# VectorE's router choice split in two, with comparison and mask issued behind the third expert chunk

### Which function is being tuned?

```python
def _L0_ffn_ref(x, w_router, b_router, w_experts, b_experts):
    gamma = jax.nn.softmax(jnp.einsum('btd,ed->bte', x, w_router) + b_router, axis=-1)
    _, expert_ids = jax.lax.top_k(gamma, N_ACTIVE)          # N_ACTIVE = 2 of 8
    mask = (expert_ids[..., None] == jnp.arange(N_EXPERTS)).any(axis=-2)
    y_all = jnp.einsum('btd,eod->bteo', x, w_experts) + b_experts
    y = jnp.einsum('bte,bteo->bto', mask.astype(x.dtype), y_all)
    return y
...
h = _layernorm(x, axis=-1) * (1 + ca) + sa
x = x + ga * _L0_attn_ref(h, L0_attn_Wqkv, L0_attn_bqkv, L0_attn_r_sigma, L0_attn_Wproj, L0_attn_bproj)
h = _layernorm(x, axis=-1) * (1 + cb) + sb
x = x + gb * _L0_ffn_ref(h, L0_ffn_w_router, L0_ffn_b_router, L0_ffn_w_experts, L0_ffn_b_experts)
```

### Which lines change?

`choose(b)` ends with the indices of the two top experts. The comparison `eq` and the `mask` that follow become a function of their own, `mark(b)`. In a regular step `mark(k-2)` is called behind `experts(k-3, 2)` and ahead of `first_residual(k-1)`. In `last` and `tail` it is called directly behind `choose`, where both instructions stood before; in step 2, which has no sample k-3, they keep their place too. So the order changes in steps 3 to 14, twelve steps. Operations and semaphores are the same.

```diff
@@ -783,6 +783,8 @@
                 for t in range(NT):
                     i = v.max_index(topi[:, t, :], top[:, t, :], logit[:, t, :])
                 i.then_inc(topi_ok, 1)
+
+            def mark(b):
                 dve.wait_ge(topi_ok, b + 1)
                 v.tensor_tensor(eq[:, :, :, :], slot_e[:, :, :, :], topi[:, :, 0:2].unsqueeze(3).broadcast_to([P, NT, 2, NE]),
                                 ALU.is_equal).then_inc(eq_ok, 1)
@@ -836,6 +838,8 @@
                     choose(k - 2)
                 if has(k - 3):
                     experts(k - 3, 2)
+                if has(k - 2):
+                    mark(k - 2)
                 if has(k - 1):
                     first_residual(k - 1)
                 if has(k + 1):
@@ -863,6 +867,7 @@
                 b = NB - 1
                 experts(b - 3, 1)
                 choose(b - 2)
+                mark(b - 2)
                 experts(b - 3, 2)
                 first_residual(b - 1)
                 second_stats(b - 1)
@@ -871,6 +876,7 @@
                 experts(b - 3, 3)
                 experts(b - 2, 0)
                 choose(b - 1)
+                mark(b - 1)
                 split_h2(b - 1)
                 experts(b - 2, 1)
                 experts(b - 2, 2)
@@ -883,6 +889,7 @@
                 normalise(b)
                 experts(b - 1, 2)
                 choose(b)
+                mark(b)
                 experts(b - 1, 3)
                 experts(b, 0)
                 experts(b, 1)
```

### Where does the old version spend its time?

The page is one execution under the profiler, slowest core; times in us unless marked ns, Lnnn a source line. Parts: engine busy times, 40 slices in busy tenths (PEclk is TensorE's granted clock), DMA queues, the critical chain, the costliest instruction groups (busy, mean ns, idle before and its releaser), DMA issues.

```text
span 224.6 us, 8205 instructions
## 1 busy us (share of the span) xinstructions
PE 210.0 (93%) x3240; PEld 150.1 (67%) x3240; DVE 174.8 (78%) x610; ACT 163.5 (73%) x234; POOL 137.3 (61%) x204
## 2 busy tenths in 40 slices
PE   7986888899999999999999999999999999999993
PEld 7653444577776767777677767676776776766792
DVE  4775441868888897988897888979888988787884
ACT  5228688877786868798777878686978777777362
POOL 5455547474866757575849577675757594435183
PEclk9997899999999999999999999999999999999999
DMA  5562424332423333434333243324242323300001
GB/s 149 149 206 99 146 87 121 117 109 84 120 85 115 95 136 86 146 90 146 92 125 93 78 128 103 118 77 149 88 148 69 140 62 107 99 23 26 3 23 48
DMA packets 22472, 22.94 MB, mean 102 GB/s; under 512 B 2330, under 2 KB 20258, under 8 KB 22434
## 3 DMA queue, kind: packets, MB, share of 16 engines
q1 hardware_dynamic: 21962, 21.79, 30.6%
q10 hardware_dynamic: 472, 0.62, 0.8%
HBM read 6.65 MB, written 2.12 MB: 39 GB/s over the span
## 4 chain that ended last, share of the span: by engine, by line
PE 69%; DVE 18%; issue 4%; DMA 3%; ACT 2%; SPq 1%; POOL 1%; POOLq 0%; ACTq 0%
PE att_ps L981 25%; PE qkv_ps L1000 8%; PE scores L961 7%; DVE acc L708 5%; DVE eq L787 4%; PE qkv_ps L1119 3%; PE qkv_ps L1009 3%; DMA st<-norm_parts 3%; PE scores L913 2%; DVE topi L784 2%; PE mid_ps L1083 2%; DVE x_all L746 2%; ACT probs L495 2%; PE qkv_ps L1121 2%; PE qkv_ps L1120 2%
## 5 line engine op out<-in xcount | busy, mean ns | idle before, releaser
L495 ACT ACTIVATE probs<-scores 128x1024 f32<-128x1024 f32 x128 | 124.3, 1022 | 12.8 <-PE scores L961 7.7
L981 PE MATMUL att_ps<-probs,vpad 128*32 128x256 f32 x1024 | 69.1, 386 | 0.0
L981 PEld LDWEIGHTS att_ps<-probs,vpad 128*32 128x32 f32 x1024 | 31.4, 110 | 16.9 <-issue 1.0
L961 PE MATMUL scores<-st 32*128 32x256 f32 x512 | 37.7, 331 | 4.6 <-ACT probs L495 2.7
L368 POOL TENSOR_TENSOR ve<-stats,eps 128x2 f32<-128x2 f32 x32 | 6.2, 193 | 43.4 <-DVE stats L688 43.4
L961 PEld LDWEIGHTS scores<-st 32*128 32x128 f32 x512 | 23.3, 184 | 13.8 <-ACT probs L495 4.7
L708 DVE SCALAR_TENSOR_TENSOR acc<-ffn_ps,mask,acc 128x128 f32<-128x128 f32 x114 | 32.0, 342 | 0.2
L411 POOL TENSOR_TENSOR sq<-qkf 128x512 f32<-128x512 f32 x15 | 15.6, 1040 | 24.6 <-DVE qkf L714 24.6
L375 POOL TENSOR_SCALAR xn<-x_all,stats,rstd 128x128 f32<-128x128 f32 x30 | 25.5, 853 | 1.6
L708 DVE SCALAR_TENSOR_TENSOR acc<-qkv_ps,mask,acc 128x128 f32<-128x128 f32 x64 | 18.0, 344 | 9.5 <-PE qkv_ps L1121 9.5
L370 POOL TENSOR_TENSOR rstd<-ve,expo 128x2 f32<-128x2 f32 x32 | 22.6, 707 | 2.5
(11 more groups left out here) (170 smaller groups left out, 428.5 us busy)
## 6 DMA issues: line engine op xcount, KB each, us to landing
st<-hl SPq DMA_DIRECT2D x47, 256.0 KB
rb_all<-rb_rows SPq DMA_DIRECT2D x16, 192.0 KB, 3.2
out_dram<-x_all SPq DMA_DIRECT2D x16, 128.0 KB, 1.9
x_all<-in_L_attn_x_dram SPq DMA_DIRECT2D x13, 128.0 KB, 3.2
st<-norm_parts SPq DMA_DIRECT2D x60, 16.0 KB
we_sb<-in_L_ffn_w_experts_dram SPq DMA_DIRECT2D x1, 512.0 KB, 5.8
w_mod_sb<-in_L_wmod_dram SPq DMA_DIRECT2D x1, 256.0 KB, 5.1
st<-hl ACTq DMA_DIRECT2D x1, 256.0 KB
```

The costliest lines, as they stand in the source:

```text
L495: nc.scalar.activation(probs[:, g, 2 * half:2 * half + 2, :], scores[:, 2 * half:2 * half + 2, :], ACT.Exp, scale=two_sigma).then_inc((exp ...
L961: i = pe.matmul(scores[:, r, t * T:(t + 1) * T], st[rows, par, g, t * P:(t + 1) * P], st[rows, par, g, T:2 * T], start=True, stop=True)
L981: i = pe.matmul(att_ps[r * ROWS:(r + 1) * ROWS, 0:T], heads[:, g * ROWS:(g + 1) * ROWS], probs[:, g, r, t * T:(t + 1) * T], start=(g == 0 ...
```

### How long did it take before?

| | |
|---|---|
| median of 3 runs | 225.71 us (224.12 to 226.25) |
| the profiled execution's own time | 226.44 us |
| its span in the trace | 224.6 us |
| PE (TensorE) busy | 210.0 us, 93% |
| DVE (VectorE) busy | 174.8 us, 78% |
| ACT (ScalarE) busy | 163.5 us, 73% |
| POOL (GpSimd) busy | 137.3 us, 61% |
| chain that ended last, by engine | PE 69%, DVE 18%, issue 4%, DMA 3%, ACT 2% |
| of it, DVE lines | acc L708 5%, eq L787 4%, topi L784 2%, x_all L746 2% |

### What was predicted before the run?

TensorE, busy almost throughout, was taken to stop 0.27 us per regular step for the first residual, behind a chain on VectorE. Twelve steps at 0.2 us save 2.4 us, giving 223.3 us, 1.1% faster, range 222.2 to 224.8.

### Faster or slower?

Run time went down by 0.94%.

The changed kernel takes 223.31 us (median of 20 runs, 221.75 to 225.5) against 225.26 us (median of 20) for the kernel before: ratio 0.9906, 95% interval 0.988 to 0.9932. It is faster by 0.94%, some 2.1 us.

A forecast was written before the change was run, and what follows sets the result against it.

The forecast's parts named there:

- The comparison shrinks: VectorE's comparison in a regular step: 0.77 us beside GpSimd's low parts, 0.19 us with GpSimd idle, so 0.58 us is contention.
- Most of it is given back: VectorE ahead of the accumulations: idles some 0.35 us for chunk 2; the residual starts only about 0.2 us earlier per step.
- The larger of the chances, 0.51: Whole kernel: faster by over 1%, chance 0.51.
- the other one, 0.43: Whole kernel: time within 1% of the kernel before, chance 0.43.
- The room in TensorE's wait: TensorE before turning the mask: 0.2 us saving fits its 0.27 us wait; 3.2 us over twelve steps if all went.
- The way to the other side: Comparison stays 0.77 us or accumulations are held: 4.3 us lost, 230.0 us; slower by over 1% had chance 0.06.

### Why was the prediction right, and where it was off?

**The main cause.** In the kernel before, VectorE's comparison of the expert indices shares its time with a 1.30 us instruction of GpSimd and ends only with it, 0.77 us for work of 0.19 us. The comparison stands ahead of the first residual, and TensorE's transposition of the mask follows the residual at a constant 0.56 us (0.55 to 0.58 in every regular step of all six kernels). The change puts the comparison where GpSimd is idle, and every regular step, taken from one transposition of the mask to the next, gets shorter: from 12.23 us to 12.04, over twelve steps 2.19 us in the traces. The measured times give the same: a ratio of 0.9906 is 0.94% of 225.26 us, or 2.1 us. With GpSimd's instruction (the low parts of queries and keys) cut short to 16 of 256 tokens and nothing moved, the comparison took 0.19 us and the kernel was 1.3% faster than before; with GpSimd kept busy beside the new place it took 0.91 us and the kernel was 2.8% slower. That settles the contention.

**The comparison shrinks.** The prediction took 0.58 us off it by one late instance with GpSimd idle. Right: the median went from 0.76 to 0.18 us. The Trainium skill, SBUF — State Buffer, section "Who interferes with whom", says that a VectorE instruction with two SBUF inputs contends with a GpSimd instruction that reads SBUF, and that one with at most one SBUF input (outside some copy-like modes) does not. The traces agree: the comparison, whose two inputs are in SBUF, ended 0.05 us after GpSimd's instruction both in its old place (103.25 after 103.20) and in the new one with GpSimd kept busy (104.97 after 104.92), while there four accumulations with their products in PSUM took 1.13 us beside GpSimd (103.01 to 104.14), as long as without it.

**Most of it is given back.** The prediction put 0.35 us of waiting for the third expert chunk against the saving, because VectorE is done with the indices before TensorE is done with that chunk. The mechanism was right and the size a little short: 0.42 us of waiting appeared in front of the accumulations. From the logits to the accumulations it is 1.28 us (forecast 1.25) instead of 1.80, and behind them come 0.33 us of comparison and mask, ahead of the residual. In sum the residual starts 2.65 us after the logits instead of 2.83. Forecast was 0.2 us per step and 2.4 us in all; the twelve steps show 0.18 and 2.19. The larger of the chances, 0.51, stood on a gain of over 1%; the 0.94% measured falls under the other one, 0.43.

**What the saving is made of.** A second way to gain was not considered. The kernel in which the mask alone was moved left the comparison at 0.77 us and was still 0.5% faster (ratio 0.9951, 0.9919 to 0.9983), although 0.3% at most was expected of it: a mask that directly follows its comparison starts 0.80 us after it, an accumulation in its place 0.69 us after it. So 0.11 us per step is to be had by putting independent work between comparison and mask, with the contention left as it is. In the full change the two stand together again, 0.22 us apart, and that gain is not made. The two parts can't be added: with GpSimd's low parts cut short, and so the contention removed, the old order gave a step of 11.95 us and the new one 12.03. The new order by itself costs 0.08 us by these medians; what pays for it is the comparison's escape from GpSimd.

**The room in TensorE's wait.** The prediction read 0.27 us of listed idle time in front of the mask's transposition as the room for gain, 3.2 us in all at most, and expected the saving to fit into it. The runs bear that out. From the start of TensorE's last scores ahead of the transposition to the transposition it took 0.77 us before, 0.61 with only the mask moved, 0.54 with the change and 0.49 in the old order with short low parts; the steps of these four kernels were 12.23, 12.12, 12.04 and 11.95 us. So the gap shrank by 0.16, 0.23 and 0.28 us while the step gained 0.11, 0.19 and 0.28 us, and no kernel gained more than 3.03 us over the twelve steps. With the change 0.03 us of gap is left by the listed end of the scores. The transposition still starts 0.56 us after the residual, and the step still follows the time from the logits to the residual (2.83, 2.72, 2.64 and 2.54 us in the same four kernels, 3.35 us and a step of 12.75 with GpSimd kept busy). The page's chain, which now gives VectorE 3% for 18%, hides that, and so does the list of waits, in which a gap of 0.10 us no longer stands. What would bound the step if the residual came earlier still is not shown.

**The way to the other side** was a comparison that stays long in its new place, with 4.3 us of loss and 230.0 us. It did not come about, as GpSimd has nothing to do there. When a GpSimd instruction was put there, the kernel took 231.44 us and its twelve steps 6.20 us more than before. The comparison was then held for 0.91 us and not for the 0.77 of the forecast. By that difference, 12 x 0.14 = 1.7 us, the loss would be about 4.5 us, so the price was about right.

In the old order with short low parts the residual waits 0.16 us for the projection, so the projection is what bounds the residual there.

### What carries over to other kernels?

When a small VectorE instruction lasts several times its usual length, look at what GpSimd does at its end: if both end together, move the VectorE instruction, not its neighbours, and check that something independent is ready to fill the place, because waiting for a product that is not there gives the saving back (here 0.4 of 0.6 us). Put independent work between an instruction and the one that reads its output. And to tell whether a dependency still bounds a loop, compare the starts of releaser and released over several kernels; that a wait is no longer listed does not say that it is gone.

### What did the runs show of the hardware?

- Contention between VectorE and GpSimd held the comparison until GpSimd's whole instruction had ended, and was no sharing of speed: 0.19 us of work became 0.77 or 0.92 us, by what was left of GpSimd's instruction, with an end 0.05 us behind it in both cases. GpSimd's own instruction kept its 1.30 us. The last comparison of the kernel before shows a third length, 0.40 us, beside another GpSimd instruction, again with its end (216.96) 0.05 us behind GpSimd's (216.91):

```profile
216.17 0.74 POOL L439 TENSOR_TENSOR gated<-prod 128x256 f32<-128x256 f32 x1
...
216.56 0.40 DVE L787 TENSOR_TENSOR eq<-slot_e,topi 128x32 f32<-128x32 f32 x1
```

- A VectorE instruction that waits for the output of the one directly ahead of it starts 0.03 us after the listed end (comparison to mask, 103.25 to 103.28); one that does not, 0.08 us before it (comparison to accumulations with only the mask moved, 102.60 to 102.52). The accumulation is another operation than the mask, so other pairs of the kernel before matter: the top values wait for the logits and start 0.04 us after their listed end (101.76 to 101.80), while the high parts, which do not wait for the sums ahead of them, start 0.09 us before theirs (100.83 to 100.74):

```profile
100.14 0.69 DVE L714 TENSOR_TENSOR qkf<-qkv_ps,bqk_col 128x512 f32<-128x512 f32 x1 [0.34 <-PE qkv_ps L1000]
100.74 0.68 DVE L720 TENSOR_TENSOR hl<-qkv_ps,bqk_col 128x512 fp32r<-128x512 f32 x1
...
101.59 0.17 DVE L776 TENSOR_TENSOR logit<-mid_ps,br_all 128x16 f32<-128x16 f32 x1 [0.17 <-PE mid_ps L1063]
101.80 0.24 DVE L780 MAX8 top<-logit 128x8 f32<-128x8 f32 x2
```

- The Trainium skill, VectorE: DVE Perf Modes, section "The DRAIN you can't avoid", reports eight copies that took the same time with and without a semaphore behind each. These rows do not contradict it, since all of these instructions have a semaphore behind them; the 0.11 us (0.03 after the listed end instead of 0.08 before it) appear where the next instruction waits for it.
